# Feed-forward: the turn-back transposes of six of eight groups move between TensorE's last products

## The edit

After round g=5's hidden products TensorE waits for the prefix sums of the choice (`s_gs`) and turns groups 0 and 1 back; groups 2 and 3 are turned after the second product of group 5, group 4 before that of group 6, and group 5 after it. Groups 6 and 7 are turned behind all products, as all eight were. The programs of VectorE and ScalarE are the same.

```diff
+    def back(g):
+        pe.wait_ge(n.s_ya,b*8+(g+1))
+        if g>=2: pe.wait_ge(n.s_yg,b*8+(g-1))
+        for i in range(4):
+            o=g%2*512+i*P
+            last=pe.transpose(PSB[:,o:o+P],n.Y[:,512*g+P*i:512*g+P*(i+1)],ident)
+        last.then_inc(n.s_yt,1)
     H(0); count(0)
     for g in range(8):
         if g<7: H(g+1)
         if 2*g+1<COUNTS: count(2*g+1)
+        if g==5: pe.wait_ge(n.s_gs,b+1); back(0); back(1)
+        if g==6: back(4)
         pe.wait_ge(n.s_ge,b*32+(4*g+4))
         if g>=2: pe.wait_ge(n.s_ya,b*8+(g-1))
         for m in range(4):
             last=pe.matmul(PSB[:,(6+g%2)*512:(7+g%2)*512],n.W2[:,m,:],n.HTL[:,g%2,m,:],start=(m==0),stop=(m==3))
         last.then_inc(n.s_y,1)
         if 2*g+2<COUNTS: count(2*g+2)
-    pe.wait_ge(n.s_gs,b+1)
-    for g in range(8):
-        pe.wait_ge(n.s_ya,b*8+(g+1))
-        if g>=2: pe.wait_ge(n.s_yg,b*8+(g-1))
-        for i in range(4):
-            o=g%2*512+i*P
-            last=pe.transpose(PSB[:,o:o+P],n.Y[:,512*g+P*i:512*g+P*(i+1)],ident)
-        last.then_inc(n.s_yt,1)
+        if g==5: back(2); back(3)
+        if g==6: back(5)
+    back(6); back(7)
     barrier(pe,n,"pe",b,1)
```

## What the kernel has to compute

```python
def _L0_ffn_ref(x, attention_mask, wr, br, w1, b1, w2, b2):
    b, s, d = x.shape                                  # 8 x 2048 x 128
    weights = (jnp.einsum('bsd,do->bso', x, wr) + br)[..., 0]
    k = max(1, int(CAPACITY * s))
    kk = k - 1 if k > 1 else 1
    _, idx = jax.lax.top_k(weights, k)
    sel_idx = idx[:, :kk]
    sel = jnp.take_along_axis(x, sel_idx[:, :, None], axis=1)
    h = jax.nn.gelu(jnp.einsum('bkd,dh->bkh', sel, w1) + b1)
    y = jnp.einsum('bkh,hd->bkd', h, w2) + b2
    w_sel = jnp.take_along_axis(weights, sel_idx, axis=1)
    y = y * w_sel[..., None]
    processed = jnp.zeros_like(x).at[jnp.arange(b)[:, None], sel_idx].set(y)
    return processed + x
```

## Where the time went without the edit

| | before |
|---|---|
| device time, median of 3 runs | 7034.55 us (7032.18 to 7036.46) |
| the profiled execution, its own time | 7049.08 us |
| span of its trace | 7047.3 us |
| TensorE matmul busy | 2995.6 us (43%) |
| VectorE busy | 3414.0 us (48%) |
| ScalarE busy | 1543.3 us (22%) |
| GpSimd busy | 2605.7 us (37%) |

### One profiled run, no edit

How to read it: one execution, slowest core, us unless ns; L and a number is a source line. 1 busy time by engine, 2 the same in 40 slices (tenths; PEclk the granted TensorE clock), 3 DMA queues, 4 the chain that set the end, 5 groups by cost and what they waited for, 6 DMA issues and landing times.

```text
span 7047.3 us, 83154 instructions
## 1 busy us (share of the span) xinstructions
PE 2995.6 (43%) x31245; PEld 1791.3 (25%) x31245; DVE 3414.0 (48%) x7000; ACT 1543.3 (22%) x3959; POOL 2605.7 (37%) x2472
## 2 busy tenths in 40 slices
PE   0011149766987897788760222222222222222204
PEld 0011138424842673376220000000000000000103
DVE  9999988576857685777661111111111111111138
ACT  0000027403730463165200111111111111111100
POOL 0000000051011000100017777777777777777450
PEclk9975569866986798698755656565655555555556
DMA  2000040002000100010022222222122222222216
GB/s 82 0 0 0 0 168 4 4 18 56 4 12 1 40 3 1 13 17 3 1 33 22 34 33 33 33 33 33 28 31 33 33 29 31 33 33 33 65 46 218
DMA packets 259879, 227.73 MB, mean 32 GB/s; under 512 B 115180, under 2 KB 223128, under 8 KB 250456
## 3 DMA queue, kind: packets, MB, share of 16 engines
q0 software_dynamic: 78944, 29.28, 6.6%
q1 hardware_dynamic: 99960, 99.91, 4.6%
q10 hardware_dynamic: 80640, 93.86, 4.3%
HBM read 100.42 MB, written 121.39 MB: 31 GB/s over the span
## 4 chain that ended last, share of the span: by engine, by line
PE 27%; issue 20%; another core or an unknown queue 19%; DVE 19%; DVEq 7%; ACT 4%; DMA 3%; POOL 1%; ACTq 1%; SPq 0%
DVE SA_ L1325 3%; PE PSB L382 2%; PE PSB L1175 2%; DVE SA_ L1315 2%; PE PSB L686 2%; PE PSB L668 2%; PE PSB L352 2%; PE PSB L526 2%; DVEq L1406 2%; PE PSB L392 1%; PE PSB L518 1%; DVE SA_ L590 1%; DMA VPAD<-s_TNT 1%; PE PSB L366 1%
## 5 line engine op out<-in xcount | busy, mean ns | idle before, releaser
L962 POOL DMA_INDIRECT SA_<-s_T,GIX x2048 | 2166.4, 1058 | 675.7 <-issue 675.7
L1175 PE MATMUL PSB<-VPAD,EH 128*128 128x512 f32 x512 | 302.0, 754 | 1994.1 <-DMA VPAD<-s_TNT 1643.1
L907 DVE TENSOR_TENSOR XPAD<-SA_ 128x256 f32<-128x256 f32 x32 | 13.6, 425 | 1789.9 <-DMA SA_<-s_T,GIX 1789.9
L954 POOL DMA_INDIRECT s_AEXP<-fill,SIX x128 | 149.6, 1169 | 1557.3 <-DVE SA_ L587 1472.2
L858 POOL DMA_INDIRECT SA_<-s_SK,BLKI x128 | 131.5, 1028 | 1484.3 <-PE PSB L710 1389.0
L1175 PEld LDWEIGHTS PSB<-VPAD,EH 128*128 128x128 f32 x512 | 121.6, 246 | 2195.3 <-DMA VPAD<-s_TNT 1681.4
L1179 PE MATMUL PSB<-SA_,EW 128*128 128x512 f32 x512 | 345.6, 824 | 342.1 <-ACT SA_ L1160 181.0
L1429 PE MATMUL PSB<-ident,SA_ 128*128 128x128 f32 x448 | 83.1, 368 | 837.1 <-DVE SA_ L1396 575.1
L303 ACT ACTIVATE PRX<-PSB,MX 128x144 f32<-128x144 f32 x1024 | 375.2, 380 | 210.3 <-DVE MX L224 210.1
L1164 ACT ACTIVATE VPAD<-PSB,PRX 128x512 f32<-128x512 f32 x128 | 87.9, 687 | 1308.8 <-remote 969.0
L1160 ACT ACTIVATE SA_<-PSB,PRX 128x512 f32<-128x512 f32 x256 | 175.9, 687 | 770.6 <-issue 327.0
(11 more groups left out here) (365 smaller groups left out, 7339.3 us busy)
## 6 DMA issues: line engine op xcount, KB each, us to landing
SA_<-s_T,GIX POOLq DMA_INDIRECT x2048
s_Y<-VPAD ACTq DMA_DIRECT2D x32, 1024.0 KB
s_R<-zero SPq DMA_DIRECT2D x96, 256.0 KB, 2.9
s_R<-XPAD ACTq DMA_DIRECT2D x32, 768.0 KB
SB_<-s_Y SPq DMA_DIRECT2D x16, 1024.0 KB, 5.5
SA_<-s_Y SPq DMA_DIRECT2D x16, 1024.0 KB, 6.2
s_AEXP<-zero SPq DMA_DIRECT2D x32, 256.0 KB, 3.0
SA_<-in_x SPq DMA_DIRECT2D x16, 512.0 KB
```

Of the source, the lines that this page charges most:

```text
L962: pool.indirect_dma_start(out=n.G[:,s,c,:],out_offset=None,in_=d["T"],in_offset=IOA(ap=n.GIX[s][:,c:c+1],axis=0)).then_inc(n.gath[s],16)
L1175: pe.matmul(PSB[:,(m%4)*512:(m%4+1)*512],n.WM1[:,m//2,(m%2)*P:(m%2+1)*P],n.TNC[:,s,:],start=True,stop=True).then_inc(n.moe_h,1)
```

## A guess before measuring

TensorE was taken to bound the last feed-forward products, then VectorE the tail behind them. Per image 12.1 us removed less 3.1 added is 9.0, times four 36 us: 7034.55 - 36 gives 6998.6 us, range 6989 to 7007 us.

## On the chip

Change in run time: -0.42%.

| | before | after |
|---|---|---|
| device time, median of 9 runs each | 7033.38 us (7027.07 to 7047.48) | 7008.89 us (6995.23 to 7028.79) |
| ratio of the runs, with its 95% interval | | 0.9958 (0.9946 to 0.9969) |
| the profiled execution, its own time | 7049.08 us | 7028.79 us |
| span of its trace | 7047.3 us | 7027.0 us |
| TensorE matmul busy | 2995.6 us | 3001.6 us |

The kernel became faster: the ratio is worth 29.5 us of 7033.38 (0.0042 times the time), with the interval from 21.8 to 38.0 us; the two medians are 24.5 us apart. The profiled pair differs by 20.3 us of span.

A forecast was written before the change was run, and what follows sets the result against it.

The forecast's parts named there:

- 12.1 us off the tail of an image: Behind an image's last feed-forward products: six groups of VectorE's gate-and-add and statistics, 2.01 us each, move under the products.
- 3.1 us added to TensorE ahead of its last product: In TensorE's chain before the last feed-forward product: six groups of transposes at 0.52 us each, from eight in 1.04 us.
- the gate would be ready in time: At TensorE's new wait in the last products: gate ready at 1336.66 us, product there starting at 1341.62, so no stall.
- the transposes would find free banks: In the last products: a 3.4 us product between pairs lets VectorE empty the two banks, so no wait on them.
- should pass through whole: Behind the feed-forward, through moments, barrier and next stage: the 9.0 us an image reaches the total time, 36 us in all.
- The strongest way to end slower: Last products and next stage's start, 34 us an image, half as long again: 68 us added, about 7066 us; slower 0.02.

## Review

### Why the prediction was right on the gain and too narrow on the time

**The cause is shown.** The kernel is faster because the gate-and-add (`X` plus gate times `Y`) and the statistics of six of eight groups on VectorE run under TensorE's last products and not behind them. From the gate, VectorE's last step in choosing the tokens, to the variance of the next normalisation an image takes 27.02 us in place of 36.33, in every image and every trace: 4 x 9.31 = 37.2 us. With only two groups' transposes moved early it took 33.23 us, a third of the gain. With the same two transposes early but VectorE held back to the last product it took 36.77 us, so moving those transposes alone gains nothing.

**The sum.** Forecast were 12.1 us off the tail of an image (six groups of VectorE's work), 3.1 us added to TensorE ahead of its last product (their transposes), net 9.0 an image and 36 in all. Measured were 11.9 off (16.09 us from the first gate-and-add to the moments of the next normalisation before; 4.15 us from group 6's, the first one behind the products, after), 2.6 added (from the gate to the first transpose's user behind the products 21.97 us after, 19.33 before), net 9.3. The term that was mis-sized most is the transposes: the row taken for them, eight in 1.04 us, includes an end that overlaps what follows (in the changed kernel eight transposes begin at 1342.88 and the product behind them at 1343.76 us, 0.88 later), and six groups cost 2.6 us, not 3.1.

**No new waits.** The forecast that the gate would be ready in time and that the transposes would find free banks held: TensorE was busy 16.35 of 16.40 us through image 0's last products, and no engine waited for the gate-and-add in any of the four images.

**The step that missed** is that the saving "should pass through whole" into the time: 6998.6 us within 6989 to 7007, where the median of nine runs was 7008.89 us. The forecast put the scatter of the stages around the feed-forward at nothing. Those are the first attention (from the variance ahead of it to the one that ends it) and the dilated attention (from its first query product to the variance that ends it). Eight traces were taken: three of the changed kernel, two of the kernel before, three of variants. In seven of them, all but that of the variant that fills TensorE's pause behind the feed-forward with spare products, the span less these two stages and less the stretch from gate to variance is 4780.6 to 4782.4 us, in both kernels and the variants alike: outside the two attentions the 37.2 us did pass through whole. The two attentions together took between 2105.8 and 2136.8 us over all eight traces. In the profiled pair they took 2120.9 us before and 2136.8 after, so the span fell by only 20.3 us; image 2's dilated attention alone took 227.06 us before and 240.45 after, with the same instructions. In images 1 to 3 this stage falls low (227 to 233 us) or high (238 to 241 us), and one such draw is worth a third of the whole gain.

The ratio of 0.9958 on the 7034.55 us that the forecast started from gives 7005.0 us; that this lies inside the range is in part luck, as a single draw moves a run by 13 us. Five later runs of the changed kernel, beside nine of the kernel before, gave 0.9946, worth 38.0 us. Both intervals (21.8 to 38.0 us and 26.8 to 49.3 us) hold 37.2 us, and smaller gains too. The three runs of the kernel before that were known beforehand lay within 4.3 us and hid the scatter, though the profiled execution's own 7049.08 us already stood 14.5 us above their median; nine runs of that kernel spread over 20.4 us, nine of the changed one over 33.6 us. The trace of the kernel before showed 227.06 beside 238.53 and 240.60 us for the dilated attention in images 1 to 3, and reading it would have widened the range.

**The strongest way to end slower** that the forecast named, a lower TensorE clock in what follows for 68 us more, did appear, far smaller, and is not shown to come from the change. Through the last products the clock stayed full. In the normalisation behind them TensorE's pause costs 1 to 2 us an image: with spare products in that pause, which nothing reads, the granted clock of image 0's normalisation was 1.00 instead of 0.53, and the stretch from the variance to the first query product 10.88 us. But the kernel before has the pause too, with 11.96 to 12.80 us for that stretch in its two traces, against 11.96 to 12.88 in three of the changed kernel. In the dilated attention the changed kernel drew a low 227.00 us in its third trace, so nothing forces the slow pattern. It had one low draw in nine, against two in six before; whether it draws them less often stays open.

### What to carry to other kernels

When one engine waits for another's whole sequence before it starts its own pass, look at what the pass needs per group and hand it over group by group; the gain is the consumer's time that fits under the producer, less what the hand-over adds to the producer. Measure the change on the stretch that it touches, in both traces, rather than on whole times. Before giving a range, compare the repeats of every later stage within the trace: if the same instructions take 227 us once and 240 us another time, the range has to hold those draws.

### What the runs showed of the hardware

The same 608 matmuls of the dilated attention, with the other engines' work equal, took 227.06 us at a mean granted clock of 0.72 and 240.45 us at 0.66 (image 2, before and after). These are mixtures of the two levels, 1.2 and 2.4 GHz: TensorE is busy about three quarters of the stage in both, and the clock falls and rises within it. In the stage's first six stretches of 20 us the shorter one was granted 1.00, 0.91, 0.66, 0.74, 0.69 and 0.84, the longer one 1.00, 0.70, 0.67, 0.67, 0.76 and 0.58. Twenty-four draws (images 1 to 3 of eight traces; image 0 took 242.8 to 254.6 us and is left out) lay at 227 to 233 us eight times and at 238 to 241 us sixteen times, with nothing between. Even images that began at the full clock, after spare products, fell on either side.

The pattern may go with the normalisation ahead of the stage. Where that took 12.42 us or more (mean granted clock 0.54 to 0.63), one draw of nine was low; where it took 11.97 us or less (0.66 to 1.00), seven of fifteen were. That is too few to show a cause, and both kernels had the long normalisations about as often: in the changed one five draws of nine followed a long one, in the kernel before three of six.

The Trainium skill (TensorE: Matmul & The Clock Gate, "What's actually happening") says that the gate's observation runs free of the kernel's start, so the number of matmuls at the low clock differs from run to run. These traces agree in that the same instructions meet the clock differently, by some 13 us in one stage of this kernel; whether the gate's observation is what picks the pattern, no run here shows.
